# Three one-hot tables of the first chunk become gathers, and the chunk gets its own order of steps

### What is the reference?

```python
e = jnp.stack([tbl_0[ids[:, 0]], ..., tbl_25[ids[:, 25]]], axis=1)   # (2048, 26, 128)
sd = jnp.einsum('bfd,bd->bf', e, dense)
ss = jnp.einsum('bfd,bgd->bfg', e, e)
pairs = ss[:, iu, ju]                       # upper triangle, 325 pairs
z = jnp.concatenate([dense, sd, pairs], axis=1)
h = jnp.concatenate([z, dense], axis=1)
h = jnp.maximum(h @ W_top1 + b_top1, 0.0)   # 607 -> 512
h = jnp.maximum(h @ W_top2 + b_top2, 0.0)   # 512 -> 256
y = h @ W_top3                              # 256 -> 1
```

### Which lines change?

In the first chunk the last three one-hot tables (columns 23 to 25, fields 14, 16 and 17) are gathered: two new steps, T8 and T9, of three gathers each, one for each half of the chunk. The chunk has seven one-hot tables, in four pairs of which the last holds one. A list FIRST gives the order of the first phase. The low parts of the three tables are made in a row after the seventh build. The ids of the second chunk's first pair are now the fifth id load, ahead of the weights.

```diff
+HEAD = 3
...
+FIRST = (
+    "O5 T0 O6 T1 T2 T3 T8 G0 O0 G1 G2 T4 G3 O1 T5 O2 T6 O3 T7 O4 T9").split()
...
-        for step in (PHASE if p < NCH - 1 else LAST if p < NCH else TAIL)
+        for step in (FIRST if p == 0 else PHASE if p < NCH - 1 else LAST if p < NCH else TAIL)
...
+def one_hot_tables(c):
+    return NO - HEAD if c == 0 else NO
...
+def pairs(c):
+    return (one_hot_tables(c) + 1) // 2
...
+UNITS = [(c, n) for c in range(NCH) for n in range(one_hot_tables(c))]
+PAIR_LIST = [(c, i) for c in range(NCH) for i in range(pairs(c))]
...
+T_LIST = [x[1:] for x in PLAN if x[0] == "T"]
...
+def slot(c, n):
+    if n >= TR_SLOTS:
+        t, field, size = n - TR_SLOTS, NG + NO - HEAD, HEAD
+        k = NG
+    else:
+        t, j = divmod(n, TR_HALF)
+        k = field = FIELD_AT[j]
+        size = SIZES[j]
...
+    return t, field, size, at + k
...
 # SyncE: ids
-                c, i = divmod(pair, PAIRS)
+                c, i = PAIR_LIST[pair]
...
-                    load_ids({5: 2, 7: 3}.get(n, PAIRS - 1))
-            loaded = PAIRS
+                    load_ids({5: 2, 7: 3}.get(n, 4))
+            loaded = 5
...
 # GpSimd
-            for i in range(NCH * TR_SLOTS):
+            for i, (c, m) in enumerate(T_LIST):
...
-                for n in range(SIZES[j]):
+                _, field, size, at = slot(c, m)
+                for n in range(size):
...
 # VectorE, build
-                if unit + 1 < NO:
+                if unit + 1 < one_hot_tables(0):
                     table_lo_part(unit + 1)
+                if unit + 1 == one_hot_tables(0):
+                    for n in range(unit + 1, NO):
+                        table_lo_part(n)
...
 # TensorE, step G
-                        pe.wait_ge(et_copied, max(EMPTIED["T", c, slot], EMPTIED["O", c, (NO - 1) // 2 * 2]) + 1)
+                        t = n // (G_STEPS // 2)
+                        whole = [EMPTIED["T", c, (t + 1) * TR_HALF - 1], EMPTIED["O", c, 2 * pairs(c) - 2]]
+                        if c == 0:
+                            whole.append(EMPTIED["T", c, TR_SLOTS + t])
+                        pe.wait_ge(et_copied, max(whole) + 1)
```

More of the change, by code:

```diff
@@ L52 @@
 PLAN = [(step[0].upper(), p + later(step[0], int(step[1:])), int(step[1:])) for p in range(-1, NCH + 1)
-        for step in (PHASE if p < NCH - 1 else LAST if p < NCH else TAIL)
+        for step in (FIRST if p == 0 else PHASE if p < NCH - 1 else LAST if p < NCH else TAIL)
         if 0 <= p + later(step[0], int(step[1:])) < NCH]
+def one_hot_tables(c):
[3 more added lines that the diff above has]
+UNITS = [(c, n) for c in range(NCH) for n in range(one_hot_tables(c))]
+UNIT = {x: i for i, x in enumerate(UNITS)}
+PAIR_LIST = [(c, i) for c in range(NCH) for i in range(pairs(c))]
+PAIR = {x: i for i, x in enumerate(PAIR_LIST)}
 SIZES = (4, 4, 4, 4)
@@ L60 @@
 TR_SLOTS = TILES * TR_HALF
-PAIRS = (NO + 1) // 2
+T_LIST = [x[1:] for x in PLAN if x[0] == "T"]
+T_AT = {x: i for i, x in enumerate(T_LIST)}
+def slot(c, n):
[6 more added lines that the diff above has]
+        size = SIZES[j]
+    width = NG + HEAD if c == 0 else NG
+    at = t * width if c == 0 else TILES * (NG + HEAD) + ((c - 1) * TILES + t) * NG
+    return t, field, size, at + k
 G_BANKS = 4
@@ L67, with ends_pair @@
 STAGES = 5
-def ends_pair(n):
-    return n % 2 == 1 or n == NO - 1
+def ends_pair(c, n):
+    return n % 2 == 1 or n == one_hot_tables(c) - 1
 STARTED = [x for x in PLAN if x[0] == "T" or x[0] == "O" and x[2] % 2 == 0]
@@ L77 @@
 EMPTIED = {(kind, c, n - n % 2 if kind == "O" else n): i for i, (kind, c, n) in enumerate(
-    x for x in PLAN if x[0] == "T" or x[0] == "O" and ends_pair(x[2]))}
+    x for x in PLAN if x[0] == "T" or x[0] == "O" and ends_pair(x[1], x[2]))}
 BLOCKS = ((6, 4, 0, 0), (14, 4, 0, 80), (10, 4, 1, 0), (0, 2, 1, 64), (22, 2, 1, 116), (24, 2, 1, 124),
@@ L116, in rows_use @@
 def rows_use(c, n):
-    i = c * TR_SLOTS + n
-    landed = sum(16 * SIZES[j % TR_HALF] for j in range(i % ROW_RING, i + 1, ROW_RING))
+    i = T_AT[c, n]
+    landed = sum(16 * slot(*T_LIST[j])[2] for j in range(i % ROW_RING, i + 1, ROW_RING))
     return i % ROW_RING, landed
@@ L145, in dlrm_tower @@
         table_lo = sb("table_lo", [128, NO, KT, D], f32r)
-        idx = sb("idx", [128, NCH * TILES * NG], i32)
+        idx = sb("idx", [128, TILES * (NCH * NG + HEAD)], i32)
         rows = sb("rows", [128, ROW_RING, TR_TABLES, D])
@@ L287, in load_ids @@
             def load_ids(pair):
-                c, i = divmod(pair, PAIRS)
-                before, half = divmod(pair - ID_RING, PAIRS)
-                wait(sp, oh_ready, (before * NO + min(2 * half + 2, NO)) * KT)
-                n = min(2, NO - 2 * i)
+                c, i = PAIR_LIST[pair]
+                if pair >= ID_RING:
+                    b, half = PAIR_LIST[pair - ID_RING]
+                    sp.wait_ge(oh_ready, (UNIT[b, min(2 * half + 2, one_hot_tables(b)) - 1] + 1) * KT)
+                n = min(2, one_hot_tables(c) - 2 * i)
                 src = ids_one_hot[c:c + 1, 2 * i:2 * i + n, :]
@@ L300, in load_dense @@
                 sp.dma_start(xt[c % 2][:, :], dense_t[:, c * CH:(c + 1) * CH]).then_inc(xt_in[c % 2], 16)
-            first = TILES * NG
+            first = TILES * (NG + HEAD)
             sp.dma_start(idx[:, 0:first], ids_gather[:, 0:first]).then_inc(idx_in[0], 16)
@@ L329, in _ @@
             for kind, c, n in PLAN:
-                if kind == "O" and ends_pair(n):
-                    pair = c * PAIRS + n // 2 + ID_RING
-                    if loaded <= pair < NCH * PAIRS:
+                if kind == "O" and ends_pair(c, n):
+                    pair = PAIR[c, n // 2] + ID_RING
+                    if loaded <= pair < len(PAIR_LIST):
                         load_ids(pair)
@@ L349, in _ @@
             pool.wait_ge(idx_in[0], 16)
-            for i in range(NCH * TR_SLOTS):
-                if i == TR_SLOTS:
+            for i, (c, m) in enumerate(T_LIST):
+                if c > 0 and T_LIST[i - 1][0] == 0:
                     pool.wait_ge(idx_in[1], 16)
@@ L354, in _ @@
                 apart(pool)
-                tile, j = divmod(i, TR_HALF)
-                for n in range(SIZES[j]):
-                    k = FIELD_AT[j] + n
+                _, field, size, at = slot(c, m)
+                for n in range(size):
                     nc.gpsimd.indirect_dma_start(
-                        out=rows[:, i % ROW_RING, n, :], out_offset=None, in_=tables[GATHERED[k]],
-                        in_offset=bass.IndirectOffsetOnAxis(idx[:, tile * NG + k:tile * NG + k + 1], 0))\
+                        out=rows[:, i % ROW_RING, n, :], out_offset=None, in_=tables[COLUMNS[field + n]],
+                        in_offset=bass.IndirectOffsetOnAxis(idx[:, at + n:at + n + 1], 0))\
                         .then_inc(rows_in[i % ROW_RING], 16)
@@ L383, in _ @@
                     last.then_inc(xt_copied, 1)
-                if kind == "O" and ends_pair(n):
-                    act.wait_ge(oh_used, (c * NO + n + 1) * KT)
+                if kind == "O" and ends_pair(c, n):
+                    act.wait_ge(oh_used, (UNIT[c, n] + 1) * KT)
                     held = n % 2 + 1
@@ L394, in _ @@
                 if kind == "T":
[L395 to L399, removed]
+                    act.wait_ge(t_done, T_AT[c, n] + 1)
+                    t, field, size, _ = slot(c, n)
+                    src = et_ps[SLOT["T", c, n] % ET_BANKS][:, 0:size * 128]
+                    nc.scalar.copy(et_fields(TILES * c + t, field, size),
+                                   src.rearrange("d (f b) -> d f b", f=size)).then_inc(et_copied, 1)
                 if kind == "G" and n % 2 == 1:
@@ L468, in build @@
             def build(unit):
-                c, n = divmod(unit, NO)
-                pair = c * PAIRS + n // 2
+                c, n = UNITS[unit]
+                pair = PAIR[c, n // 2]
                 if n % 2 == 0:
@@ L507, in _ @@
             for kind, c, n in PLAN:
-                if kind == "O" and c * NO + n + 1 < NCH * NO:
-                    build(c * NO + n + 1)
+                if kind == "O" and UNIT[c, n] + 1 < len(UNITS):
+                    build(UNIT[c, n] + 1)
                 if kind == "G" and c == 0 and n < 4:
@@ L561, in _ @@
                     pe.wait_ge(rows_in[place], landed)
-                    for k in range(SIZES[n % TR_HALF]):
+                    for k in range(slot(c, n)[2]):
                         last = nc.tensor.transpose(ps[:, k * 128:(k + 1) * 128], rows[:, place, k, :], ident[:, :])
@@ L567, in _ @@
                     for k in range(KT):
-                        at = (c * NO + n) * KT + k
+                        at = UNIT[c, n] * KT + k
                         pe.wait_ge(oh_ready, at + 1)
@@ L579, in _ @@
                     if n % (G_STEPS // 2) == 0:
-                        slot = (n // (G_STEPS // 2) + 1) * TR_HALF - 1
-                        pe.wait_ge(et_copied, max(EMPTIED["T", c, slot], EMPTIED["O", c, (NO - 1) // 2 * 2]) + 1)
```

(8 more changed lines are left out.)

### Where does the old version spend its time?

The page is one execution under the profiler, slowest core; times in us unless marked ns, Lnnn a source line. Parts: engine busy times, 40 slices in busy tenths (PEclk is TensorE's granted clock), DMA queues, the critical chain, the costliest instruction groups (busy, mean ns, idle before and its releaser), DMA issues.

```text
span 374.0 us, 14392 instructions
## 1 busy us (share of the span) xinstructions
PE 337.8 (90%) x6278; PEld 312.3 (84%) x6278; DVE 243.8 (65%) x727; ACT 187.7 (50%) x270; POOL 246.3 (66%) x263
## 2 busy tenths in 40 slices
PE   0777867997999999999999999999999999989986
PEld 0765756997899989998999889989999898978874
DVE  1999959985596649754977478664984497511121
ACT  2343725563564456373754466545637365364532
POOL 5777676777777777777777777777777777720000
PEclk9999989998999999999999999999999999999999
DMA  7999652346533653364435443365335533340000
GB/s 172 251 240 244 202 153 73 105 108 143 128 115 93 142 142 99 89 144 125 113 82 129 127 130 105 95 147 136 107 92 133 131 107 89 74 110 16 4 2 0
DMA packets 41115, 43.92 MB, mean 117 GB/s; under 512 B 25614, under 2 KB 29946, under 8 KB 41052
## 3 DMA queue, kind: packets, MB, share of 16 engines
q1 hardware_dynamic: 32844, 26.20, 27.3%
q0 software_dynamic: 8192, 16.79, 17.6%
q10 hardware_dynamic: 16, 0.01, 0.0%
HBM read 38.12 MB, written 4.85 MB: 115 GB/s over the span
## 4 chain that ended last, share of the span: by engine, by line
PE 75%; DVE 12%; ACT 6%; DMA 3%; issue 2%; SPq 0%; ACTq 0%; DVEq 0%
PE et_ps L571 36%; PE g_ps L590 12%; PE m_ps L545 10%; DVE one_hot L476 7%; PE et_ps L563 7%; PE m_ps L631 7%; DVE table_lo L465 3%; ACT et L390 2%; ACT et L398 2%; PE m_ps L640 2%; DMA idb<-ids_one_hot 2%; DMA et<-tbl_in 2%; PE et_ps L600 1%; DVE w_lo L461 1%; DVE w_hi L459 1%
## 5 line engine op out<-in xcount | busy, mean ns | idle before, releaser
L358 POOL DMA_INDIRECT rows<-tbl_in,idx x256 | 245.4, 959 | 83.4 <-issue 71.3
L476 DVE TENSOR_SCALAR one_hot<-idb,first_row 125x256 fp32r<-125x256 int32 x640 | 200.0, 384 | 61.3 <-DMA idb<-ids_one_hot 35.5
L571 PE MATMUL et_ps<-one_hot,table_hi 125*128 125x256 f32 x640 | 170.7, 302 | 20.9 <-DVE one_hot L476 20.8
L571 PE MATMUL et_ps<-one_hot,table_lo 125*128 125x256 f32 x640 | 163.0, 288 | 0.0
L571 PEld LDWEIGHTS et_ps<-one_hot,table_hi 125*128 125x128 f32 x640 | 125.5, 196 | 26.6 <-issue 14.8
L571 PEld LDWEIGHTS et_ps<-one_hot,table_lo 125*128 125x128 f32 x640 | 126.0, 197 | 0.0
L398 ACT COPY et<-et_ps 128x512 f32<-128x512 f32 x64 | 80.3, 1259 | 23.3 <-PE et_ps L563 22.7
L390 ACT COPY et<-et_ps 128x256 f32<-128x256 f32 x80 | 48.6, 728 | 56.4 <-PE et_ps L571 56.3
L590 PEld LDWEIGHTS g_ps<-et 128*27 128x27 f32 x4096 | 46.6, 104 | 20.7 <-ACT et L398 6.1
L590 PE MATMUL g_ps<-et 128*27 128x26 f32 x4096 | 56.4, 192 | 8.2 <-ACT et L398 4.7
L411 ACT COPY gram<-g_ps 128x416 f32<-128x416 f32 x32 | 29.5, 921 | 49.8 <-PE g_ps L590 45.5
(11 more groups left out here) (58 smaller groups left out, 205.8 us busy)
## 6 DMA issues: line engine op xcount, KB each, us to landing
idb<-ids_one_hot SPq DMA_DIRECT2D x40, 256.0 KB
gram_rows<-gram SPq DMA_DIRECT2D x28, 169.0 KB
rows<-tbl_in,idx POOLq DMA_INDIRECT x256
et<-tbl_in SPq DMA_DIRECT2D x6, 448.0 KB
xt<-dense_t SPq DMA_DIRECT2D x8, 128.0 KB, 2.5
raw<-tbl_in SPq DMA_DIRECT2D x2, 448.0 KB
gram<-tbl_in SPq DMA_DIRECT2D x2, 448.0 KB
zt_raw<-gram_rows SPq DMA_DIRECT2D x14, 48.0 KB
```

The costliest lines, as they stand in the source:

```text
L358: nc.gpsimd.indirect_dma_start(out=rows[:, i % ROW_RING, n, :], out_offset=None, in_=tables[GATHERED[k]], in_offset=bass.IndirectOffsetOnA ...
L476: nc.vector.tensor_scalar(one_hot[0:KP, at % OH_RING, :], idb[0:KP, pair % ID_RING, n % 2, :], first_row[0:KP, 0:1], float(k), ALU.subtrac ...
L571: last = nc.tensor.matmul(ps[:, n % 2 * CH:(n % 2 + 1) * CH], part[0:KP, n, k, :], one_hot[0:KP, at % OH_RING, :], start=k == 0 and part i ...
```

### How long did it take before?

| | before |
|---|---|
| time, median of 3 | 377.8 us (377.49 to 379.02) |
| profiled execution: its time, its span | 375.83 us, 374.0 us |
| TensorE matmul busy | 337.8 us (90%) |
| VectorE busy | 243.8 us (65%) |
| GpSimd busy | 246.3 us (66%) |
| ScalarE busy | 187.7 us (50%) |

### What happened to the run time?

New time over old: 0.9746, so faster.

The changed kernel takes 368.0 us (median of 4 runs, 367.0 to 369.44), the kernel before 377.64 us beside it: ratio 0.9746, 95% interval 0.9696 to 0.9796. It is 9.6 us faster. Timed again later, beside the kernel before, it took 367.76 us against 376.07 us, ratio 0.9779 (0.9747 to 0.981). The profiled execution has 368.76 us and a span of 367.0 us.

What follows compares the result with a forecast made beforehand. VectorE was taken to bound the first chunk, TensorE the rest. Removed builds (9.2 us) and the ids' wait (6.39 us), discounted to some 10 us, were to leave about 9 us of gain: 369.0 us, range 366.3 to 373.0 us.

Steps and rivals of the forecast that it cites:

- What binds at the start: First chunk: VectorE sets the pace, building each one-hot table in about 3.1 us; from the second chunk on TensorE is the limit.
- Two terms of the sum: VectorE before the second chunk: 24 removed builds of 384 ns, 9.2 us, and the 6.39 us wait for its first ids.
- the discount on them: The two savings do not add up, because of low parts, a late third table and earlier weight splits: some 10 us.
- VectorE's lead: VectorE's first build for the second chunk was to start some 10 us earlier.
- What TensorE makes of the lead: About 9 us of VectorE's earlier start was to last to TensorE's mark at 70.26 us, in the second chunk.
- How much of the gain lasts to the end: After the first phase, the gain was to be kept, as gathers still left TensorE 4 to 5 us.
- The step that failed: End of second chunk: 17.2 us of slack, less gathers 3.6 us later and TensorE 9 us earlier, leaves 4 to 5 us.
- only 3.6 us later: GpSimd's gathers: six more cost 7.5 us, less two pauses of 2.18 and 1.68 us that were to go.
- The rival: First-chunk gathers and bunched ScalarE copies delay the first Gram products, GpSimd becomes the limit: about 381 us; slower had chance 0.05.

### Why was the prediction right, and which of its steps missed?

The forecast was 369.0 us, within 366.3 to 373.0 us, and the kernel took 368.0 us against 377.64 us before, ratio 0.9746 (0.9696 to 0.9796).

**Main cause.** VectorE reaches the second chunk of 256 rows earlier, because two things in front of it went together: the builds of three one-hot tables, 7.5 us, and a wait of 4.40 us for that chunk's ids, from which its one-hot matrices are built. Its first build for the second chunk starts at 38.43 us instead of 50.39 us. Either alone gives much less. With only the id load moved ahead of the weights, that build starts at about 46.2 us and the kernel takes 373.24 us; with only the tables taken out, VectorE's wait for the ids grows to 9.14 us, the build starts at 48.09 us and the kernel takes 372.84 us. The kernel before took 376.15 us beside both.

**What binds at the start.** The prediction said that VectorE sets the pace in the first chunk. The trace bears it out: before the change VectorE goes from build to low part to build without rest from 36.39 to 46.0 us, and all of it stood in front of the second chunk.

**Two terms of the sum were mis-sized, and so was the discount on them.** The prediction took 9.2 us for the removed builds and 6.39 us for the wait, said that these do not add up, and put VectorE's lead at some 10 us. Its prices were too high. Eight builds of 384 ns do not take 3.1 us: they overlap, and the three tables took 2.64, 2.33 and 2.52 us. The 6.39 us are the length of the ids' DMA; VectorE was still building while it ran and stood for 4.40 us. At these prices the two do add up, 7.5 + 4.4 = 11.9 us, and the lead measured is 12.0 us. The discount had a reason that did not come true: the third table's high part, expected late, was there at 36.15 + 1.04 = 37.19 us, in time for VectorE, while before the change it was started only at 38.13 us. Too high a price and too large a discount cancelled for the most part; that was luck.

**What TensorE makes of the lead.** The prediction put it at about 9 us at the end of the first phase. Measured are 9.6 us (the phase's last transposes at 60.05 us instead of 69.66 us; 60.92 us in a second profile, 8.7 us). The way there was not foreseen. TensorE stood 3.29 us until four copies of ScalarE in a row were done, and its first one-hot matmul of the second chunk came only 6.3 us earlier, at 44.59 us instead of 50.89 us. The rest came back behind it: before the change TensorE waited another 2.52 us for VectorE at 62.38 us, and with VectorE further ahead that wait is gone.

**How much of the gain lasts to the end.** At the end of the first phase it is 8.7 to 9.6 us. By the medians the kernel is 9.6 and 8.3 us faster in two timings, so the phases behind seem to keep nearly all of it, as forecast. The profiles show less: their spans are 367.0 and 366.8 us after the change and 374.0 us before, 7.0 and 7.2 us, so that 1.5 to 2.6 us are given back on the way. The profiled execution of the kernel before, at 375.83 us, was faster than its median of 377.64 us, and which of the two is nearer the truth is not settled.

**The step that failed: 4 to 5 us of slack left between gathers and TensorE.** There is next to none. The prediction took the slack from the end of a gather's instruction on GpSimd to its use, at the last transposes of the second chunk. There 3.0 us are left by that measure: the last gather ends at 92.62 + 0.94 = 93.56 us and is used at 96.56 us. But rows come later than the end of the instruction. After the change the last gather for the fourth transposes of the second chunk is

```profile
72.61 0.95 POOL L395 DMA_INDIRECT rows<-tbl_in,idx  x1 [0.30 <-issue]
```

It ends at 73.56 us, and the transposes that wait for it start at 76.65 us, 3.1 us later:

```profile
76.65 0.63 PE L603 MATMUL et_ps<-ident,rows 128*128 128x128 f32 x4 [1.59 <-DMA rows<-tbl_in,idx]
```

The Trainium skill, Perfetto Trace Analysis, section "DMA Instruction — SWDGE (GPSIMD)", says that the end which the profiler reports for such a DMA is that of writing its descriptors, not of moving the data; the 3.1 us agree with that. The prediction also put the gathers only 3.6 us later, six more at 1.25 us each less two pauses of 2.18 and 1.68 us. At these transposes they are 73.56 - 67.78 = 5.8 us later (their last gather before the change started at 66.84 us and took 0.94 us), at the end of the chunk 4.8 us. Each pause held the 0.30 us that lie between any two gathers, and after the change one new pause and one slow gather came in:

```profile
33.47 0.99 POOL L395 DMA_INDIRECT rows<-tbl_in,idx  x1 [0.92 <-PE et_ps L603]
...
37.35 1.97 POOL L395 DMA_INDIRECT rows<-tbl_in,idx  x1 [0.30 <-issue]
```

With six more gathers, whose rows nobody uses, the kernel took 374.12 us, 6.6 us more than the changed one by the ratios, of the 7.5 us that GpSimd spent on them. With 4 to 5 us in hand it would have been some 3 us more. But the missing slack did not cost the forecast much: with five gathers fewer behind the table loads the kernel took 366.79 us against 367.76 us, a difference within the noise. In two profiles of the changed kernel TensorE waits 2.5 us for gathered rows between 58 and 180 us, and not at all. The gathers have become about as tight as TensorE, and hardly tighter.

**The rival.** That the copies on ScalarE and the later gathers would eat the whole gain, at about 381 us, was seen in part: 3.29 us of standing before the first Gram products (the dot products among a row's embeddings). It delayed the use of a 12.0 us lead and did not take it away.

### What carries over to other kernels?

Before crediting work that is taken off an engine, ask what the engine waits for next: here 7.5 us of removed builds were worth 3.3 us as long as the next ids were asked for behind the weights, and 5 to 6.5 us once they weren't (0.9918 less 0.9779 or 0.9746, of 376 us). Look also for the load that only looks hidden because the engine is still busy. When work moves to another engine, count slack to the landing of its data, not to the end of the instruction, and test it by adding some of that work for nothing: six useless gathers, 7.5 us of GpSimd's time, made the kernel 6.6 us slower, so the new engine had little room left.

### What did the runs show that was not expected?

- **A stand of TensorE in the last Gram steps.** The chain before, in the last chunk:

```profile
352.30 0.65 PE g_ps L590 x47
352.96 0.07 issue
353.02 0.62 PE g_ps L590 x45
```

and after:

```profile
344.17 1.03 PE g_ps L633 x68
345.19 1.13 issue
346.33 0.26 PE g_ps L633 x9
```

The work is the same, and the profile shows nothing that TensorE waited for. Every profile of a kernel with the new order of the first phase has it (0.67 to 1.13 us in six), and neither of the two without it does. From the last transposes to the end the first profile after takes 367.0 - 338.2 = 28.8 us, the one before 374.0 - 346.3 = 27.7 us, so some 1 us of the gain is given back here. Its cause was not tried.

- **TensorE's clock at the start.** After the change TensorE was busy for 1.81 us from 36 to 42 us, and from 42 to 50 us its granted clock was 0.64:

```profile
36.00:42.00 6.00, 1.81 (x12) 1.15 (x11) 5.80 (x13) 5.85 (x9) 4.89 (x4) 0.91 0.67 196
42.00:50.00 8.00, 6.17 (x209) 5.88 (x210) 7.44 (x17) 2.24 (x3) 6.04 (x7) 0.64 0.78 242
```

(windows: stretch, length, busy time of TensorE, its weight loads, VectorE, ScalarE and GpSimd, granted clock, DMA share, GB/s.) The one-hot step of 3.51 us falls in it; at the full clock, as at 53.70 us, it takes 1.88 us. So most of it ran at the lower of the two levels, 1.2 GHz. This looks like a price of the change, but the kernel before pays it as well, only later: there TensorE stood 1.87 us and 1.30 us between 47 and 51 us, and its first one-hot step of the second chunk took 3.53 us.

```profile
50.00:58.00 8.00, 7.04 (x218) 6.59 (x219) 7.51 (x22) 2.24 (x3) 5.11 (x6) 0.79 0.22 60
```
